# Masks of the run scans in PSUM, and a new order of TensorE's products in the last stage

### What is the reference?

```python
h = jnp.maximum(_layernorm(x, axis=-1), 0.0)
# third layer: a matrix per edge, summed at the edge's end node
weights = (edge_attr_8 @ edge_w + edge_b).reshape(-1, 16, 16)
msg = jnp.einsum('eoi,ei->eo', weights, h[src])
x = x + (h @ root_w + root_b).at[dst].add(msg)

h = jnp.maximum(_layernorm(x, axis=-1), 0.0)
# fourth layer: three graph convolutions (16 -> 32 -> 64 -> 128) and three linear layers (128 -> 64 -> 32 -> 16)
def gcn_conv(x, W, b):
    h = x @ W
    msg = h[src_and_self] * (deg ** -0.5)[src_and_self] * (deg ** -0.5)[dst_and_self]
    return segment_sum(msg, dst_and_self) + b
out = relu(gcn_conv(h, W1, b1)); out = relu(gcn_conv(out, W2, b2)); out = relu(gcn_conv(out, W3, b3))
out = relu(out @ Wl1 + bl1); out = relu(out @ Wl2 + bl2); out = relu(out @ Wl3 + bl3)
x = x + out
```

### Which lines change?

`Runs` holds one mask in PSUM in place of two in SBUF, and ScalarE writes the mask for a chunk once the scan of the chunk before it is through (before: of the chunk two back). In TensorE's part of a turn of `node_gcn`, the second linear layer (`third`) comes ahead of the transposes of the new chunk's `agg0`, and the first layer's product of that chunk goes from the end of its turn into the next turn, behind `fourth` and ahead of the second `first`.

```diff
 class Runs:
-    def __init__(self, core, sb, n_, W, run_mask):
+    def __init__(self, core, sb, ps, n_, W, run_mask):
         self.nc, self.W, self.run_mask = core.nc, W, run_mask
-        self.sums, self.mask = sb(n_ + "sums", [P, 2, W, G + 1]), sb(n_ + "mask", [P, 2, W, G + 1])
+        self.sums, self.mask = sb(n_ + "sums", [P, 2, W, G + 1]), ps(n_ + "mask", [P, W, G + 1])
...
         v.wait_ge(self.mask_in, c + 1)
-        self.nc.vector.tensor_tensor_scan(flat(self.sums[:, k]), flat(self.mask[:, k]), flat(adds), 0.0,
+        self.nc.vector.tensor_tensor_scan(flat(self.sums[:, k]), flat(self.mask[:]), flat(adds), 0.0,
                                           ALU.mult, ALU.add).then_inc(self.scanned, 1)
 
     def spread_mask(self, act, c, k):
 
-        since(act, self.scanned, 2 * c - 2)
-        self.nc.scalar.copy(self.mask[:, k], self.run_mask[:, cols(c, 1), :].to_broadcast([P, self.W, G + 1])).then_inc(self.mask_in, 1)
+        since(act, self.scanned, 2 * c)
+        self.nc.scalar.copy(self.mask[:], self.run_mask[:, cols(c, 1), :].to_broadcast([P, self.W, G + 1])).then_inc(self.mask_in, 1)
...
                 if o:
                     fourth(o)
+                if b:
+                    pe.wait_ge(tu0_in, b[0] + 1)
+                    pe.wait_ge(l1_read, b[0])
+                    for q in range(2):
+                        mm = mmul(p_l1[:, q * TG * D2:(q + 1) * TG * D2], tu0[:, q, :], w1[:], start=True, stop=True)
+                    mm.then_inc(l1_in, 1)
                 if g:
                     first(g, 1)
...
+                if g:
+                    third(g)
                 if a:
                     pe.wait_ge(agg0_in, a[0] + 1)
...
                     mm.then_inc(t0_in, 1)
-                if g:
-                    third(g)
-                if a:
-                    pe.wait_ge(tu0_in, a[0] + 1)
-                    pe.wait_ge(l1_read, a[0])
-                    for q in range(2):
-                        mm = mmul(p_l1[:, q * TG * D2:(q + 1) * TG * D2], tu0[:, q, :], w1[:], start=True, stop=True)
-                    mm.then_inc(l1_in, 1)
```

More of the change, by code:

```diff
@@ L1006, in edge_layer @@
     WE = 2 * D * D
-    runs = Runs(core, sb, "el_", D, m["run_mask"])
+    runs = Runs(core, sb, ps, "el_", D, m["run_mask"])
     idx, rows = sb("el_idx", [P, 2, G], I32), sb("el_rows", [P, 2, G, D])
@@ L1159, in gcn_first @@
     ctx, sb, ps = stage(core)
-    runs = Runs(core, sb, "gf_", D, m["run_mask"])
+    runs = Runs(core, sb, ps, "gf_", D, m["run_mask"])
     node = NodeBase(core, io, d, sb, ps, "gf_", nbase, ndinv, 0)
@@ L1326, in gcn_next @@
     consts, lanes_ready, lanes_turned = sem(n_ + "consts"), sem(n_ + "lanes_in"), sem(n_ + "lanes_turned")
-    runs = Runs(core, sb, n_, W2, m["run_mask"])
+    runs = Runs(core, sb, ps, n_, W2, m["run_mask"])
     node = NodeBase(core, io, d, sb, ps, n_, nbase, ndinv, EC // 2) if nbase is not None else None
```

### Where does the old version spend its time?

How to read it: one execution, slowest core, us unless ns; L and a number is a source line. 1 busy time by engine, 2 the same in 40 slices (tenths; PEclk the granted TensorE clock), 3 DMA queues, 4 the chain that set the end, 5 groups by cost and what they waited for, 6 DMA issues and landing times. The chain is left out here.

```text
span 5869.6 us, 57168 instructions
## 1 busy us (share of the span) xinstructions
PE 2903.8 (49%) x11892; PEld 1748.8 (30%) x11892; DVE 3733.5 (64%) x6955; ACT 1601.4 (27%) x3602; POOL 4336.8 (74%) x4025
## 2 busy tenths in 40 slices
PE   0788888888701111111188830002333444369998
PEld 0455554445401011011155520001111222134444
DVE  7799998889875555555377755554444222258886
ACT  1566666666500000000000000001111111135555
POOL 5777777777768888888677767776775777578882
PEclk9999999999999999999999999999999999999999
DMA  5322222222222222222111112222222222355552
GB/s 207 103 62 62 62 62 61 61 61 62 51 61 29 37 29 30 37 29 30 13 17 17 17 24 32 32 32 31 38 37 33 31 34 36 46 157 146 164 150 78
DMA packets 471728, 337.72 MB, mean 58 GB/s; under 512 B 319855, under 2 KB 426592, under 8 KB 471038
## 3 DMA queue, kind: packets, MB, share of 16 engines
q0 software_dynamic: 177360, 78.71, 14.1%
q1 hardware_dynamic: 240264, 235.20, 13.2%
q10 hardware_dynamic: 54054, 23.29, 1.4%
HBM read 190.56 MB, written 152.56 MB: 58 GB/s over the span
## 5 line engine op out<-in xcount | busy, mean ns | idle before, releaser
L646 PE MATMUL p_w<-att_ef,att_w 17*128 17x512 f32 x784 | 704.6, 1076 | 45.3 <-DMA att_ef<-in_ef_t 22.2
L861 POOL DMA_INDIRECT l_nodes<-ms_total,ms_to x392 | 615.1, 1569 | 133.3 <-issue 120.7
L892 PE MATMUL p_ms<-one_only,ms_same_before 128*128 128x49 bf16 x392 | 85.5, 218 | 1068.3 <-DVE ms_same_before L981 1068.3
L1666 POOL DMA_INDIRECT final_nodes<-fs_rows,end_f x392 | 416.2, 1062 | 141.2 <-issue 118.8
L589 POOL DMA_INDIRECT att_xsr<-x_and_h,att_xsi x392 | 411.0, 1048 | 144.6 <-issue 91.7
L1292 POOL DMA_INDIRECT g_rows<-t3b_rows,g_idx x392 | 416.0, 1061 | 136.1 <-issue 125.6
L1292 POOL DMA_INDIRECT g_rows<-t3a_rows,g_idx x392 | 399.8, 1020 | 134.1 <-issue 124.4
L846 POOL DMA_INDIRECT ms_a<-att_nodes,ms_idx x392 | 396.8, 1012 | 137.9 <-issue 104.8
L607 POOL DMA_INDIRECT att_nodes<-att_rows,att_end x392 | 398.1, 1015 | 125.2 <-issue 118.5
L1292 POOL DMA_INDIRECT gf_rows<-t_rows,gf_idx x392 | 390.3, 996 | 133.8 <-issue 124.9
L1057 POOL DMA_INDIRECT el_rows<-l_nodes,el_idx x392 | 378.2, 965 | 139.4 <-issue 124.1
(11 more groups left out here) (337 smaller groups left out, 7927.8 us busy)
## 6 DMA issues: line engine op xcount, KB each, us to landing
final_nodes<-att_zeros SPq DMA_DIRECT2D x98, 512.0 KB
ng_f<-final_nodes SPq DMA_DIRECT2D x56, 896.0 KB
ms_srow<-in_src_rows SPq DMA_DIRECT2D x28, 896.0 KB
x_and_h<-ft_row ACTq DMA_DIRECT2D x14, 896.0 KB
att_pen<-pen_row SPq DMA_DIRECT2D x98, 128.0 KB
t3c_rows<-g_row SPq DMA_DIRECT2D x28, 448.0 KB, 2.7
fs_rows<-t3c_rows POOLq DMA_DIRECT2D x24, 448.0 KB, 5.7
ft_x<-in_x SPq DMA_DIRECT2D x14, 448.0 KB
```

Of the source, the lines that this page charges most:

```text
L646: mm = nc.tensor.matmul(p_w[u][:, q, :], weights[:, (2 * q + u) * P:(2 * q + u + 1) * P], ef[:, k, :], start=True, stop=True)
L861: nc.gpsimd.indirect_dma_start(out=d["a1"][:, :], out_offset=bass.IndirectOffsetOnAxis(ap=to_idx[:, g, t:t + 1], axis=0), in_=total[:, g, ...
L1666: nc.gpsimd.indirect_dma_start(out=d["f"][:, :], out_offset=bass.IndirectOffsetOnAxis(ap=m["end_f"][:, e * G + t:e * G + t + 1], axis=0), ...
```

### How long did it take before?

| what | value |
|---|---|
| time, median of 3 runs | 5870.21 us (5866.03 to 5873.11) |
| the profiled execution: its own time, its span | 5871.56 us, 5869.6 us |
| busy, of the span: GpSimd | 4336.8 us (74%) |
| VectorE | 3733.5 us (64%) |
| TensorE, products | 2903.8 us (49%) |
| ScalarE | 1601.4 us (27%) |
| first to last start of the scans of `edge_layer` | 2942.4 to 3427.5 us |
| of `gcn_first` | 3466.4 to 3963.2 us |
| of `gcn_next`, 32 columns | 4012.9 to 4520.6 us |
| of `gcn_next`, 64 columns | 4578.3 to 5103.0 us |
| first to last start of the scatters of `node_gcn` | 5128.7 to 5773.5 us |

### What did the forecast say?

The prediction took GpSimd's gathers to set the pace in the four edge stages. From 5870 us it took 68 us for the masks and 5 us for the last stage's order, giving 5797 us, range 5772 to 5826.

### Did it help?

Run time went down by 1.3%.

The changed kernel takes 5789.77 us (median of 4 runs, 5780.65 to 5792.54), the kernel before 5868.12 us beside it (4 runs). The ratio is 0.9871, with a 95% interval of 0.9858 to 0.9885: 78 us less. The profiled execution took 5792.54 us, with a span of 5790.6 us.

The account below looks back on a forecast made before the run.

Parts of the forecast that it names:

- a mask in PSUM frees the gathers: Edge stages: scan reading two SBUF operands keeps GpSimd off SBUF; a mask in PSUM ends the 2.68 us gather.
- The sizes for 64 and 32 columns: Edge stages with 64-column and 32-column scans: predicted savings of 42 us and 18 us from freed gathers.
- the 1.73 us read from one chunk: 64-column stage: time per chunk that the gather under the scan goes on after the scan's end.
- The 18 us: 32-column stage: saving estimated at 0.7 us per chunk, with 27 us at most.
- the single mask adds no wait: Edge stages: ScalarE reaches the mask only behind work that VectorE starts after the previous scan, so no wait is added.
- The 16-column stages: `edge_layer` and `gcn_first`: scans a quarter as long, losing 0.1 to 0.2 us per chunk, 8 us in both.
- the net of the turn: Last stage: two TensorE waits filled, less a new wait; net 0.1 us a turn over 56 turns, 5 us.
- The new wait: Last stage: the fourth product comes about 0.5 us ahead of the ScalarE result that it needs.
- The way to the other side: Rival: scan holds GpSimd wherever its mask lies, delayed product costs VectorE; 5892 us, chance 0.03 for slower by over 0.2%.
- The delayed product of the first layer: Last stage, half of that rival: the delayed first-layer product costs VectorE 0.4 us a turn, 22 us.
- its large term: Four edge stages: freed gathers save 68 us together, all on the path.
- the last stage's term: Last stage: TensorE's new order saves a net 0.1 us a turn, 5 us over 56 turns.

### Why was the prediction right, and which terms were off?

The main cause of the measured 78 us: in the stages over the edges, GpSimd's gathers set the pace, and VectorE's scan held a gather that began under it as long as it read both its operands from SBUF. With the masks in PSUM alone the kernel took 0.9899 of the time before, and the gather under the 64-column scan 0.95 us in place of 2.69 us; with the same single mask in SBUF that gather still took 2.69 us and the ratio was 0.9985, its interval holding 1. In the traces of before and after the four edge stages lost 66.1 of 80.8 us, and the last stage 14.7. Before the change the gathers that began under a scan took 65.2 us longer, all four stages together, than as many of the median 944 ns; after it none of them took more than 0.95 us. In the last stage the new order of TensorE's products is the cause: alone it made that stage 12.2 us shorter.

- That a mask in PSUM frees the gathers, was right. The prediction drew it from VectorE operations with one operand in PSUM, under which gathers ran unhindered. The Trainium skill says the same in "SBUF — State Buffer", section "Who interferes with whom": a VectorE instruction with two SBUF inputs contends with a GpSimd instruction that reads SBUF, one with at most one such input, outside VectorE's two-port modes, does not. The pair of runs that differ only in the mask's place agrees, with 2.69 against 0.95 us.
- The sizes for 64 and 32 columns, 42 and 18 us, were right: 43.2 and 17.6 us. The first came from the mean of all gathers, which bounds the loss: the trace before shows 43.3 us lost under these scans. But the 1.73 us read from one chunk was no mean: 27 gathers were held, by 1.60 us on average. The 18 us were an estimate of 0.7 us a chunk, which over 28 chunks makes 20. The trace before shows 15.7 us lost under the 32-column scans, 23 of 28 chunks holding a gather by 0.68 us on average. The other 2 us that this stage gained are in gathers under other VectorE operations, and no run shows why these fell; so that the sum met 17.6 us is in part luck. That the single mask adds no wait held too.
- The 16-column stages were put at 8 us and gave 5.3: 4.7 in `edge_layer`, 0.6 in `gcn_first`. The term that was mis-sized is that of `gcn_first`: 0.1 to 0.2 us a chunk were taken for both stages, from the scan's length alone (0.66 us against 2.16 us, nearly a third and not the quarter that the prediction names). For `edge_layer` that fits: 22 of its 28 scans held a gather, 5.1 us in all. In `gcn_first` only 5 did, 1.1 us in all. Whether a gather is held depends on whether it begins under the scan, and early in it. Before the change, a chunk of `edge_layer` and, behind it, one of `gcn_first`:

```profile
3086.49 0.66 DVE L121 TENSOR_TENSOR_SCAN el_sums<-el_mask,el_sums 128x240 f32<-128x240 f32 x1
3086.75 1.14 POOL L1057 DMA_INDIRECT el_rows<-l_nodes,el_idx  x1 [0.30 <-issue]
...
3484.57 0.94 POOL L1292 DMA_INDIRECT gf_rows<-t_rows,gf_idx  x1 [0.30 <-issue]
...
3485.08 0.66 DVE L121 TENSOR_TENSOR_SCAN gf_sums<-gf_mask,y 128x240 f32<-128x240 f32 x1
...
3485.82 0.94 POOL L1292 DMA_INDIRECT gf_rows<-t_rows,gf_idx  x1 [0.30 <-issue]
```

  The second scan begins 0.51 us into one gather and is over 0.08 us before the next begins; neither is held, so nothing was to be won there. In 17 of the 28 chunks of `gcn_first` no gather began under the scan and it fell into a running one, in `edge_layer` in 3. A 2.16 us scan cannot miss like that, since a gather starts about every 1.25 us. In `gcn_first` the mean gather was 996 ns and is 994: what lengthens gathers there is other VectorE work. In a later chunk of it, before the change,

```profile
3707.16 0.63 DVE L175 TENSOR_TENSOR gf_nb_sq<-gf_nb_xc 128x448 f32<-128x448 f32 x1
3707.20 1.39 POOL L1292 DMA_INDIRECT gf_rows<-t_rows,gf_idx  x1 [0.30 <-issue]
```

  a gather that begins under a product whose two inputs are both in SBUF (here twice the same tile) takes 0.45 us longer; the change does not touch that product.
- The last stage was put at 0.1 us a turn, 5 us; the usual turn became 0.26 us shorter, the stage 14.7 us. The mechanism was as told: TensorE's waits of 0.41 us for the new rows and of 0.20 us for ScalarE went, and a new one ahead of the fourth product came. The mis-sized term is the net of the turn. The new wait was put at about 0.5 us and is 0.42, which leaves 0.19 us; and the second linear layer now starts 0.07 us before the end that the profile gives the second layer's products (5250.79 and 5250.86 us). Before the change, 4.22 us passed from the end of the second layer's products (5330.34 + 1.79 = 5332.13 us) to the second first-product (5336.35 us); after it 3.95 us (from 5249.07 + 1.79 = 5250.86 to 5254.81 us). With the order alone, masks in SBUF, the turn was 11.65 us, so the turn's gain belongs to the order. Two things in the 14.7 us were in no term: the third turn of the stage fell from 14.56 to 12.02 us (11.89 with the order alone), and VectorE waited 8.0 us in all, seven times, for stores of results, some of it on the path.
- The way to the other side had two halves. That the scan would hold GpSimd wherever its mask lies, is refuted by the 0.94 us gather under it. The delayed product of the first layer was to cost VectorE 0.4 us a turn; VectorE still waits for ScalarE's square root later in the turn, 1.47 us in a turn before the change (at 5330.44 us) and 1.02 us in one after (at 5249.16 us), 76.7 and 50.6 us in all 56 turns. So the delay came out of a wait that VectorE had anyway.

The four edge stages were put at 68 us and gave 66.1; the last stage was put at 5 us and gave 14.7. So the sum, 73 us, is near the measured 78 because its large term was right; the last stage's term was off by a factor of three.

### What carries over to other kernels?

Where GpSimd's indirect transfers set the pace, look at their longest durations, not at the median, and at what VectorE runs beside them: an operation with two SBUF operands can hold them to its end, and an operand that ScalarE writes anyway can go to PSUM at no cost that shows here. Count the gathers that began while such an operation ran: before the change one did under 27 of 28 scans of 2.16 us, and all of these were held; of the 0.66 us scans 22 of 28 held one in one stage and 5 of 28 in another, by their place. In a software pipeline, a move that fills one wait often only hands it to the next operation; follow the engine to the same point of the next turn before counting it, and move that operation too. When the turn gets shorter, look at what runs beside the pipeline: here the scatters on GpSimd had nearly the pace of the turns.

### What did the runs show that was not expected?

- A held gather ends a nearly fixed time after the scan: 4812.92 to 4813.67 us and 4832.14 to 4832.90 us in the 64-column stage before (0.75 and 0.76 us), 4275.47 to 4276.22 us in the 32-column one (0.75 us). Gathers into which an operation with two SBUF inputs comes 0.26 us or 0.36 us after their start took 0.95 and 0.94 us (at 4816.47 and 3210.30 us, before). So in these rows only something early in a gather is held; what that is, no run here shows.
- The hold is one-sided in this kernel: the scans took 2156 to 2159 ns before and 2156 to 2157 ns after.
- ScalarE's copy of the 16-column mask in `edge_layer` is a little shorter into PSUM, median 374 in place of 401 ns; it is on no path here.
- The new order brought the last stage to the pace of GpSimd's scatters. In the kernel after, the chain of work that ended last gives these scatters 6% of the span, where before it gave TensorE 7%. The chain and VectorE's timeline at the place where it leaves them:

```profile
5626.06 0.03 POOLq L1658
...
5626.10 0.33 SPq L1642
...
5626.48 6.69 DMA out_rows<-ng_res
```

```profile
5633.39 0.29 DVE L1884 TENSOR_TENSOR ng_res<-ng_p_e,node_base 128x128 f32<-128x128 f32 x1 [1.90 <-DMA out_rows<-ng_res]
```

  SyncE issues the load of a later chunk's rows (L1642), which waits for the scatters, and behind it, in the order of the program, the store of results; the store lands late, and VectorE waits to write the next results. The usual turn is the same 11.64 us in the part where the chain runs over GpSimd (5240.15 to 5251.79 us) as where it runs over TensorE, so the scatters hold single turns only. But from the first row load on GpSimd to the last (5104.67 to 5641.96 us, 23 chunks of scatters) a chunk took 23.36 us on average, and two turns of 11.65 us are 23.3. From these numbers I estimate that a still shorter turn would gain next to nothing as long as the scatters run; no run tried one.
